# Attention: the transposes of the output and of the column maxima at two places instead of one

**Profiler page.** How to read it: one execution, slowest core, us unless ns; L and a number is a source line. 1 busy time by engine, 2 the same in 40 slices (tenths; PEclk the granted TensorE clock), 3 DMA queues, 4 the chain that set the end, 5 groups by cost and what they waited for, 6 DMA issues and landing times.

```text
span 1722.2 us, 42709 instructions
## 1 busy us (share of the span) xinstructions
PE 1685.7 (98%) x15044; PEld 922.2 (54%) x15044; DVE 1517.6 (88%) x2770; ACT 1377.9 (80%) x2683; POOL 201.9 (12%) x346
## 2 busy tenths in 40 slices
PE   6999999989999999999999999999999999999998
PEld 5899888877444444444444444444444444444443
DVE  7655666566999999999999999999999999999991
ACT  5655665554688888888898888898888889888897
POOL 2111011100011010101101111101111110111011
PEclk9999999999899999999999999999999999999999
DMA  4344434443211112211212121212221221211110
GB/s 148 118 128 146 130 117 129 141 136 99 71 48 58 46 57 54 67 49 58 57 45 65 56 62 45 57 46 64 56 61 46 58 57 52 68 49 58 46 36 14
DMA packets 79090, 124.67 MB, mean 72 GB/s; under 512 B 11488, under 2 KB 47712, under 8 KB 78944
## 3 DMA queue, kind: packets, MB, share of 16 engines
q1 hardware_dynamic: 76640, 114.21, 22.6%
q0 software_dynamic: 2304, 8.39, 1.6%
HBM read 70.65 MB, written 50.86 MB: 71 GB/s over the span
## 4 chain that ended last, share of the span: by engine, by line
PE 51%; DVE 15%; issue 8%; DVEq 1%; POOL 0%; ACT 0%
PE ps_out L1066 21%; DVE max_halves L983 15%; PE ps_scores L1046 15%; PE ps_maxima L176 12%; PE ps_maxima L1081 2%; DVEq L99 1%; PE ps_maxima L1074 0%; DVE max_cols L990 0%; DVEq L114 0%; POOL out L918 0%; POOL Y L914 0%; POOL o_norm L902 0%; ACT o_t L952 0%; DVE rec L997 0%; ACT turned L945 0%
## 5 line engine op out<-in xcount | busy, mean ns | idle before, releaser
L983 DVE TENSOR_REDUCE max_halves<-ps_maxima 128x1 f32<-128x512 f32 x2008 | 1222.6, 682 | 7.9 <-PE ps_maxima L176 1.0
L931 ACT ACTIVATE probs<-ps_scores 128x512 f32<-128x512 f32 x2048 | 1081.9, 600 | 122.8 <-PE ps_scores L1046 100.3
L1046 PE MATMUL ps_scores<-q_stack,k_stack 50*128 50x512 f32 x2048 | 715.1, 442 | 1.1 <-PEq L181 1.1
L176 PE MATMUL ps_maxima<-k_stack,q_stack 48*128 48x512 f32 x2008 | 677.5, 442 | 1.2 <-DVE max_halves L983 1.1
L1066 PE MATMUL ps_out<-probs,v_tile 128*17 128x344 f32 (+3 forms) x8192 | 592.2, 384 | 0.0
L1046 PEld LDWEIGHTS ps_scores<-q_stack,k_stack 50*128 50x128 f32 x2048 | 326.8, 185 | 236.2 <-ACT probs L931 185.3
L176 PEld LDWEIGHTS ps_maxima<-k_stack,q_stack 48*128 48x128 f32 x2008 | 312.7, 185 | 165.9 <-DVE max_halves L983 157.5
L1066 PEld LDWEIGHTS ps_out<-probs,v_tile 128*17 128x17 f32 x8192 | 163.2, 96 | 261.7 <-issue 229.1
L413 ACT ACTIVATE hf<-psA,b1c 128x512 f32<-128x512 f32 x128 | 88.8, 694 | 140.9 <-PE psA L639 139.6
L894 POOL CAST max_hi<-max_neg 16x128 fp32r<-16x128 f32 x63 | 17.6, 279 | 881.3 <-ACT max_neg L938 881.3
L561 DVE TENSOR_TENSOR hl<-hf,hh 128x512 fp32r<-128x512 f32 x128 | 84.1, 687 | 11.9 <-ACT hh L414 11.9
(11 more groups left out here) (84 smaller groups left out, 1008.8 us busy)
## 6 DMA issues: line engine op xcount, KB each, us to landing
qk_parts<-qk_st SPq DMA_DIRECT2D x128, 256.0 KB
q_stack<-qk_parts SPq DMA_DIRECT2D x128, 128.0 KB
k_stack<-qk_parts SPq DMA_DIRECT2D x128, 128.0 KB
v_pairs<-v_st SPq DMA_DIRECT2D x16, 544.0 KB, 6.8
v_tile<-v_pairs SPq DMA_DIRECT2D x64, 136.0 KB
xin<-x SPq DMA_DIRECT2D x16, 512.0 KB, 7.2
q_stack<-qk_parts SPq DMA_DIRECT2D x128, 64.0 KB
k_stack<-qk_parts SPq DMA_DIRECT2D x128, 64.0 KB
```

Of the source, the lines that this page charges most:

```text
L176: return nc.tensor.matmul(bank, q_stack[rows, qt * P:(qt + 1) * P], k_stack[rows, kh * BANK:(kh + 1) * BANK], start=True, stop=True)
L931: nc.scalar.activation(pr[:, t % NP, s, :], sc[:, score_bank(it, j, 4 * t + s), :], ACT.Exp, scale=1.0 / D ** 0.5).then_inc(probs_ready, 1)
L983: nc.vector.tensor_reduce(mpart[:, j % 2, s:s + 1], mx[:, max_bank(j, n), :], AX_X, ALU.max).then_inc(maxima_taken, 1)
L1046: nc.tensor.matmul(sc[:, score_bank(it, j, s), :], ks[r][rows, kt * P:(kt + 1) * P], qs[r][rows, qh * BANK:(qh + 1) * BANK], start=True, s ...
```

**Old kernel.**

| | before |
|---|---|
| time, median of 3 | 1726.96 us |
| time of the profiled execution | 1723.96 us |
| its span | 1722.2 us |
| granted TensorE clock, mean | 0.993 |
| busy PE / DVE / ACT / POOL | 98% / 88% / 80% / 12% |
| maxima reduce (L983, DVE), mean of one | 682 ns |
| exponential (L931, ACT), mean of one | 600 ns |
| join of the key halves (L990, DVE), mean of one | 186 ns |
| reciprocal (L997, DVE), mean of one | 245 ns |
| transpose of the column maxima (L1074, PE), mean of one | 277 ns |
| transpose of one block of the output (L1081, PE), mean of one, four to a pair | 286 ns |
| idle of PE's weight loads before L1074, ended by the join, 600 to 1650 us | 30.2 us in 53 |
| idle of PE's weight loads before L1081, ended by a maxima reduce, 600 to 1650 us | 12.3 us in 52 |

**Task.**

```python
# x: (8, 1024, 256), 16 heads of 16
q = (x @ Wq.T).reshape(B, S, H, Hd)
k = (x @ Wk.T).reshape(B, S, H, Hd)
v = (x @ Wv.T).reshape(B, S, H, Hd)
energy = jnp.einsum('bqhd,bkhd->bhqk', q, k)
attn = jax.nn.softmax(energy / jnp.sqrt(jnp.float32(D)), axis=-1)
out = jnp.einsum('bhqk,bkhd->bqhd', attn, v).reshape(B, S, D)
...
xn = _layernorm(x, axis=-1)
x = x + _L0_attn_ref(xn, ...) + _L0_ffn_ref(xn, ...)   # ffn: relu(xn W1 + b1) W2 + b2, W1 and W2 made ternary
```

**Change tried.** The output's transposes go behind `product(0)` of the two steps that begin at LAG = 2, those of the column maxima behind `product(1)` of the two that begin at TURN = 4; before, both stood behind `product(0)` at TURN. Each borrows one bank by itself, at max slot OUT_AT = 27 and COLS_AT = 6, and for three slots the ring has three banks, where it had two for two slots. ACT's copies, the reciprocal and POOL's rows move with them: `max_neg` is copied in the step after TURN, behind two exponentials, and POOL's two operations for the next rows stand behind the normalisation. The join stays where it was on DVE. The last pair's wait for the copy goes into `turn_o`.

```diff
--- before.py
+++ after.py
@@ -52,7 +52,8 @@
 LAG = 2
 VCOLS = ((0, 344), (344, BANK), (0, 176), (176, BANK))
 VB = 3 * STEPS // 2
-FIRST = 3
+COLS_AT = 6
+OUT_AT = 27
 LOADS = 9 * 16
 EARLY_LOADS = 8 * 16
 EARLY_PAIRS = 2
@@ -817,17 +818,17 @@
 
             return ((UN * it + j) * SLOTS + s) % NS
 
-        def max_bank(j, i):
-
-            return (2 * (j - 1) + (i if i < FIRST else i + 2)) % 4
+        def max_bank(j, n):
+
+            return (2 * j + n + (n >= COLS_AT) + (n >= OUT_AT)) % 4
 
         def cols_bank(j):
 
-            return (2 * (j + 1) + FIRST) % 4
+            return (2 * (j + 2) + COLS_AT) % 4
 
         def out_bank(j):
 
-            return (2 * (j + 1) + FIRST + 1) % 4
+            return (2 * (j + 1) + OUT_AT + 1) % 4
 
         def products_done(t):
 
@@ -905,14 +906,14 @@
             rows(1)
             for n in range(PAIRS):
                 b, g, j = n // (2 * UN), n // UN % 2, n % UN
-                if n + 2 < PAIRS:
-                    rows(n + 2)
                 norm_o(n)
 
                 pool.wait_ge(o_normed, n + 1)
                 yv = Y[:, 2 * b + g, :, j * 2 * HD:(j + 1) * 2 * HD].rearrange("p (q t) c -> p t q c", q=2)
                 nc.gpsimd.tensor_tensor(yv, yv, on[:].rearrange("p (t q a) c -> p t q (a c)", q=2, a=2),
                                         ALU.add).then_inc(y_added, 1)
+                if n + 2 < PAIRS:
+                    rows(n + 2)
                 if j == UN - 1:
                     pool.wait_ge(y_added, n + 1)
                     pool.dma_start(out[b, :, g * P:(g + 1) * P].rearrange("(t p) c -> p t c", p=P),
@@ -957,15 +958,18 @@
                         if t == LAG and not (first and j == 0):
 
                             copy_o(it, j - 1)
-                        if t != TURN:
-                            exps(it, j, t, range(4))
-                        else:
+                        if t == LAG:
                             exps(it, j, t, range(3))
-                            if not (last and j == UN - 1):
-                                copy_rows(it, j + 1)
                             if not (first and j == 0):
                                 copy_turned(it, j - 1)
                             exps(it, j, t, range(3, 4))
+                        elif t == TURN + 1:
+                            exps(it, j, t, range(2))
+                            if not (last and j == UN - 1):
+                                copy_rows(it, j + 1)
+                            exps(it, j, t, range(2, 4))
+                        else:
+                            exps(it, j, t, range(4))
 
             for it in range(NIT):
                 body(it, it == 0, it == NIT - 1)
@@ -1012,7 +1016,7 @@
                         elif maxing:
                             maxima(it, j + ahead, 2 * g)
                             maxima(it, j + ahead, 2 * g + 1)
-                        if t == TURN + 1 and not (first and j == 0):
+                        if t == LAG + 1 and not (first and j == 0):
                             reciprocal(it, j - 1)
 
             looped(dve, NIT, {UN, UN * SLOTS}, body)
@@ -1026,12 +1030,12 @@
                 if n == 0 and not (isinstance(it, int) and UN * it + j < EARLY_PAIRS):
 
                     wait(pe, loaded[r], it, LOADS, LOADS * (j // UN + 1) - (EARLY_LOADS if r < EARLY_PAIRS else 0))
-                if n == FIRST + 2:
-                    waitp(pe, rows_copied, it, j - 2, 1, 1)
-                elif n == FIRST + 3:
-                    waitp(pe, out_copied, it, j - 2, 1, 0)
+                if n == COLS_AT + 3:
+                    waitp(pe, rows_copied, it, j, 1, -1)
+                elif n == OUT_AT + 3:
+                    waitp(pe, out_copied, it, j, 1, -1)
                 else:
-                    before = n - 2 if n in (FIRST, FIRST + 1) else n - 4
+                    before = n - 3 if n in range(COLS_AT, COLS_AT + 3) or n in range(OUT_AT, OUT_AT + 3) else n - 4
                     waitp(pe, maxima_taken, it, j, SLOTS, before + 1 - 2 * EARLY_TWOS)
                 max_matmul(nc, mx[:, max_bank(j, n), :], qs[r], ks[r], n ^ 1).then_inc(maxima_mm, 1)
 
@@ -1068,30 +1072,26 @@
                                               stop=(t == STEPS - 1), skip_group_check=True)
                 mm.then_inc(pv_mm, 1)
 
-            def turn_cols(it, j):
-
+            def turn_cols(it, j, last):
+
+                if not (last and j == UN - 1):
+                    waitp(pe, maxima_taken, it, j + 1, SLOTS, COLS_AT - 3 - 2 * EARLY_TWOS)
                 waitp(pe, cols_ready, it, j, 1, 1)
                 nc.tensor.transpose(mx[0:2 * NT, cols_bank(j - 1), 0:P], mcol[:],
                                     ident[:]).then_inc(cols_turned, 1)
 
             def turn_o(it, j):
 
+                if isinstance(it, int) and UN * it + j + 2 >= PAIRS:
+                    pe.wait_ge(maxima_taken, SLOTS * (PAIRS - 1) - 2 * AHEAD)
+                    waitp(pe, out_copied, it, j, 1, 0)
+                else:
+                    waitp(pe, maxima_taken, it, j + 2, SLOTS, OUT_AT - 3 - 2 * EARLY_TWOS)
                 waitp(pe, o_copied, it, j, 1, 1)
                 for n in range(4):
                     mm = nc.tensor.transpose(mx[:, out_bank(j + 1), n * P:(n + 1) * P],
                                              osb[:, n * P:(n + 1) * P], ident[:])
                 mm.then_inc(o_turned, 1)
-
-            def turns(it, j, first, last):
-
-                if not (last and j == UN - 1):
-                    turn_cols(it, j + 1)
-                if last and j + 2 >= UN:
-                    waitp(pe, out_copied, it, j, 1, -1)
-                else:
-                    waitp(pe, maxima_taken, it, j, SLOTS, SLOTS + FIRST - 2 - 2 * AHEAD)
-                if not (first and j == 0):
-                    turn_o(it, j - 1)
 
             def maxima_of(j, t, first, last):
 
@@ -1122,14 +1122,16 @@
                         score_slot(it, j, 4 * t + 2)
                         maxima(2)
                         product(0)
-                        if t == TURN:
-                            turns(it, j, first, last)
+                        if t == LAG and not (first and j == 0):
+                            turn_o(it, j - 1)
                         maxima(3)
                         score_slot(it, j, 4 * t + 3)
                         score_slot(it, j, 4 * t + 4)
                         maxima(4, 5)
                         score_slot(it, j, 4 * t + 5)
                         product(1)
+                        if t == TURN and not (last and j == UN - 1):
+                            turn_cols(it, j + 1, last)
                         score_slot(it, j, 4 * t + 6)
                         maxima(6, 7)
                         score_slot(it, j, 4 * t + 7)
@@ -1140,7 +1142,6 @@
                 body(it, it == 0, it == NIT - 1)
             for block in range(3):
                 products(NIT - 1, UN - 1, STEPS - LAG, block)
-            pe.wait_ge(out_copied, PAIRS - 1)
             turn_o(NIT - 1, UN - 1)
```

**Predicted.** DVE sets the attention part's pace, PE follows closely. A pair falls from 19.92 to 19.4 us, a gain of about 0.45 us; over some 60 pairs 27 us, giving 1700 us, range 1684 to 1730 us.

**Outcome.** Change in run time: -1.0%.

The kernel after took 1709.07 us, the median of 4 runs (1707.16 to 1711.41), beside 1727.43 us for the kernel before (4 runs): a ratio of 0.9896, 95% interval 0.9881 to 0.9912, 18.4 us less. The profiled execution of after took 1711.41 us with a span of 1709.6 us; it was the slowest of the four.

A forecast was written before the change was run, and what follows sets the result against it.

The forecast's parts named there:

- the size of DVE's floor: Attention pair before: eight reduces back to back take 4.65 us, so DVE alone needs about 19.1 of 19.92 us; 0.8 us starved.
- That PE waited for the join: At the transposes before the change, PE waits for the join; the change removes this wait, as the join is done long before.
- That the two transposes in a row, with two banks lent, made PE late and DVE starve: Before: PE does both transposes in a row, gives two banks away and needs 6 us to catch up; DVE starves 0.8 us.
- The starving left behind the output's transposes: Output's 0.66 us of PE work stays in one gap; three banks of reduces cover some 0.4 us, leaving 0.3 us starved.
- The columns' transpose was to fall where DVE is busy with the join: About 0.3 us of PE work for the columns falls where DVE itself spends its time on the join.
- The way to the other side: Row maxima move 2.9 us later; if landing is late, PE stalls every pair: 1 us more each, 1760 us. Slower overall: 0.17.

**Why the prediction was right, and where a step was off.**

The main cause of the gain of 18.4 us: PE no longer stands still for a lent bank ahead of `product(1)` in the double step (two steps of `body`) that has the join of the key halves, and so DVE finds full banks more often. DVE reduces 32 banks of maxima a pair, PE fills them, and both go through a ring of four PSUM banks, from which each transpose borrows one. Before, DVE had to wait for PE for 0.26 us a pair behind the transposes; now it waits 0.11 us. The reciprocal of 0.16 us has gone to where it costs nothing by itself. A pair of heads takes 19.58 us in place of 19.90. The two parts do not simply add: with the reciprocal and POOL's order alone put back the pair took 19.61 us (1708.55 us in all); DVE's waits shrank to some 0.03 us, as PE filled banks during the pause. What counts is that the two transposes stand in different double steps, each lending a bank where PE hardly waits for it. With the output's transposes alone moved, and the reciprocal and the copy with them, the kernel took 1718.0 us, with those of the columns alone 1727.36 us, no gain at all; the sum of the halves, 0.14 and 0.02 us a pair, is half of the whole, 0.32.

Why the place of the lent bank matters: where it is lent ahead of `product(1)` at the step with the join, a max slot of that stretch has to wait for the reduce of slot 2, which the join has put back by 0.31 us. In the kernel before it was slot 4, as two banks were lent; timeline of the kernel before:

```profile
1008.12 0.77 PE L1066 MATMUL ps_out<-probs,v_tile 128*17 128x344 f32 x8
...
1009.15 0.42 PEld L1081 LDWEIGHTS ps_maxima<-ident,o_t 128*128 128x128 f32 x4 [0.24 <-DVE max_halves L983]
...
1010.34 0.19 PEld L176 LDWEIGHTS ps_maxima<-k_stack,q_stack 48*128 48x128 f32 x2 [0.30 <-DVE max_halves L983]
```

From this `product(0)` to `product(1)` at 1011.01 us PE took 2.89 us. A plain double step has 1.69 us there, and the two transposes cost PE some 0.7 us (0.5 and 0.2, measured with reduces of 480 columns); so PE stood still for about 0.5 us. In the kernel after, the stretch from `product(0)` to `product(1)`, which starts at 1005.81 us, takes 1.69 us, as in a plain step; timeline:

```profile
1004.12 0.77 PE L1070 MATMUL ps_out<-probs,v_tile 128*17 128x344 f32 x8
```

With only one of the two transposes moved, slot 5 has the wait for the reduce of slot 2, and PE stands still for 0.41 us. That this comes back as reduces that find no full bank is read from the order of the rows: in each of these kernels DVE's added waits come among the first eight reduces behind the join. With the whole change, PE's order unchanged, and only the bank for the columns lent at slot 4 instead of 6, the wait was there again with 0.42 us, one of 0.24 us for ACT's copy beside it, and the kernel took 1745.36 us, 36 us more. This shows that lending early is enough to lose more than the gain; how much of the 36 us belongs to each of its two waits was not told apart.

Point by point:

- The forecast said faster, 1700 us, with 1684 to 1730 us as the range. It was faster, 1709.07 us, inside the range; of the 27 us forecast 18.4 came. The forecast's own figures, 19.92 and 19.4 us a pair, give 0.5 us and 31 us, not 0.45 and 27. That the time fell into the range is in part luck: the steps below were wrong in size or in kind, and half of the gain by DVE's account, the reciprocal, was not in the sum.
- The step that failed was the size of DVE's floor. The forecast took 4.65 us, the time of a double step with nothing else in it, for eight reduces back to back, and so a floor of 19.1 us and 0.8 us of starved DVE before. DVE's start-to-start distance is 0.598 us, so eight take 4.78 us; the double step of 4.77 us was the one that DVE sets, and that of 4.65 us is PE's own pace while it is catching up: with DVE's reduces cut to 480 columns, eight in 4.52 us, a plain double step still took 4.65. With the join and the reciprocal DVE's floor was 19.6 us before, and only 0.26 us was starved, not 0.8. A gain of 0.45 us a pair would have needed all of these 0.26 us and the reciprocal's 0.16 as well; 0.32 us came.
- That PE waited for the join was wrong. In the kernel before the join was over at 1008.48 us and PE began the column transpose at 1008.82, when it had streamed the product; with the column transpose left at that place and the output's moved, it was the same. The 0.57 us of idle weight loads named with the join are the time of the product ahead of it.
- That the two transposes in a row, with two banks lent, made PE late and DVE starve was right in kind; the wait was for the lent banks. The starving left behind the output's transposes was forecast at 0.3 us and measured 0.07.
- The columns' transpose was to fall where DVE is busy with the join. It starts 2.7 us behind the join; its double step takes 5.02 us in place of 4.65, and DVE waits 0.04 us behind it.
- The reciprocal's move was not in the sum. It takes 0.16 us off DVE's floor, yet moved back it cost only 0.03 us a pair.
- The way to the other side was there, but small. The row maxima were to move 2.9 us later. ACT's copy did, by 2.8 us, and the last of their DMAs goes out 3.4 us later; in five of 62 pairs of the profiled execution the first score slot had to wait for them, which made these pairs longer by 0.65, 0.97, 0.26, 0.68 and 0.88 us, 3.4 us in all. In the worst of them a store of the output was issued just ahead; timeline of the kernel after:

```profile
1086.26 0.93 POOL L919 DMA_DIRECT2D out<-Y  x1
...
1087.81 1.19 SPq L164 DMA_DIRECT2D q_stack<-max_hi  x1
...
1089.04 0.63 SPq L164 DMA_DIRECT2D q_stack<-max_lo  x1
...
1092.21 0.49 PE L1050 MATMUL ps_scores<-q_stack,k_stack 50*128 50x512 f32 x1 [0.91 <-DMA q_stack<-max_lo]
```

In four of the five a store of the output was issued some 0.1 us ahead of the first of the four row DMAs; in the fifth, at 1583.5 us, none was near, and behind 11 of the 15 stores that have a pair behind them no pair was longer. So the store alone does not explain it; what delays the rows stays open.

What bounds the kernel now is both engines. DVE needs 32 x 0.598 + 0.31 = 19.45 us a pair and PE about 19.28 us (the pair with reduces of 480 columns, where PE does the same work; the kernel took 1689.49 us); the pair takes 19.58. With three of four output transposes left out it still took 19.55 us (1707.09 us). A chain of waits that runs wholly over PE did not mean that PE alone was the bound.

**What to carry to other kernels.**

To find the floor of an engine, take the start-to-start distance of its instructions where it is never idle; a period in which another engine sets the pace can come out shorter, as it did here by 0.13 us in 4.78. Where two engines lie within 1% of each other and hand buffers round in a ring, as here, try side work that borrows a buffer in different periods, and lend the buffer as late as its use allows, away from a delay of the engine that gives buffers back. Check the halves of such a change by themselves before crediting either: here 0.14 and 0.02 us made 0.32 together.

**What the runs showed of the hardware.**

A reduce of 128x512 f32 out of PSUM shows a length of 0.68 us, but the next one starts 0.598 us after it; with 480 columns the distance is 0.565 us. That is 1.03 ns for a column. The Trainium skill, page "VectorE: DVE Perf Modes", section "The TRN2 errata — SBUF-src ops pay a fixed extra latency per instruction", gives VectorE 0.96 GHz; by an estimate from that, one column a cycle would be 1.04 ns, and the measured slope agrees. From the same table an estimate for 512 columns from PSUM is (120 + 512) / 0.96 = 658 ns; the 682 ns of one reduce lie 4% above it and the 598 ns between two below it, and the measurements decide. A small DVE operation on SBUF that needs the result of the one before it costs more than its distance to the next: the join, 0.19 us long, costs 0.31 us, because the reduce ahead of it, 0.68 us long, has to finish: the join starts 0.80 us behind that reduce's start, not 0.60.

At the change to the attention part, which lies near 435 us and not at 500, the granted clock of TensorE falls for a while, and for how long differs from run to run. Busy times in windows (PE, PEld, DVE, ACT and POOL, then the granted clock, DMA share and GB/s), first of the kernel before:

```profile
435.00:440.00 5.00, 4.82 (x18) 2.87 (x18) 4.67 (x9) 4.04 (x8) 1.84 (x2) 0.66 0.46 121
440.00:445.00 5.00, 5.00 (x19) 2.50 (x20) 4.79 (x9) 1.68 (x3) 0.00 (x0) 0.50 0.55 144
445.00:450.00 5.00, 4.54 (x38) 1.82 (x34) 4.19 (x7) 2.66 (x5) 0.00 (x0) 0.81 0.42 101
450.00:455.00 5.00, 4.30 (x43) 2.04 (x41) 4.91 (x10) 3.36 (x7) 0.73 (x2) 1.00 0.13 51
```

and of the kernel after:

```profile
435.00:440.00 5.00, 3.88 (x19) 2.02 (x18) 4.52 (x9) 3.02 (x7) 1.84 (x2) 1.00 0.27 71
440.00:445.00 5.00, 4.90 (x16) 2.47 (x18) 5.00 (x10) 2.60 (x6) 0.00 (x0) 0.55 0.54 151
445.00:450.00 5.00, 5.00 (x35) 2.16 (x27) 3.50 (x6) 2.24 (x6) 0.00 (x0) 0.50 0.51 132
450.00:455.00 5.00, 5.00 (x26) 1.71 (x25) 4.68 (x10) 1.90 (x5) 0.00 (x0) 0.50 0.13 50
455.00:460.00 5.00, 5.00 (x47) 2.11 (x41) 3.59 (x6) 3.11 (x7) 0.73 (x2) 0.75 0.09 31
```

The first part of both kernels is the same. Ahead of the fall PE had been busy for 3.88 of 5 us in the kernel after. It then stood at the lower of its two levels, 1.2 GHz (0.50 in the rows), until about 447 us before and 457 us after. The second join came at 453.17 us in place of 451.42, and the next one 21.74 us behind it in place of 19.80: 3.7 us together. Of these 1.3 us were there already at the first join (425.29 and 423.99 us), in front of this fall; near 40 us the clock had been lower in the kernel after alone, 0.77 from 35 to 40 us and 0.89 from 40 to 45, where the kernel before had 1.00. The fall near 440 us thus accounts for at most 2.4 us. With the 3.4 us of waits for row maxima these 3.7 us account for most of why the profiled executions differ by 12.6 us and not by 20. The kernel with the reciprocal apart had a mean granted clock of 0.89 from 430 to 460 us, where after had 0.72, and spanned 1705.3 us to 1709.6. Over the four runs of after, the mean granted clock and the time go together: 0.990 with 1711.41 us, 0.992 with 1709.86, 0.993 with 1708.29, 0.994 with 1707.16. The Trainium skill, page "TensorE: Matmul & The Clock Gate", section "What's actually happening", says that the gate has two levels only and that the time at the lower one differs between runs of one kernel; these rows agree: 0.50 and 1.00, with other values only where a row holds a change, and about 10 us at the lower level before, 17 us after.
